# Gathers with a bound on the index in a sparse graph layer

**Profiler page.** The page is one execution under the profiler, slowest core; times in us unless marked ns, Lnnn a source line. Parts: engine busy times, 40 slices in busy tenths (PEclk is TensorE's granted clock), DMA queues, the critical chain, the costliest instruction groups (busy, mean ns, idle before and its releaser), DMA issues.

```text
span 311.3 us, 2893 instructions
## 1 busy us (share of the span) xinstructions
PE 167.6 (54%) x658; PEld 128.0 (41%) x658; DVE 250.2 (80%) x547; ACT 170.0 (55%) x193; POOL 123.7 (40%) x157
## 2 busy tenths in 40 slices
PE   1524632633629745375197886965647568556400
PEld 0413422422428544264175665743445356334200
DVE  1798499899899999789979989985019799999920
ACT  2468858868856689579656878782000222222230
POOL 5010110110527306105267756657777776551200
PEclk9999967567558995695687997978758899997855
DMA  7999999999999999999999999999533453342240
GB/s 230 414 414 424 413 416 418 412 418 408 411 410 410 403 416 416 397 421 417 393 421 400 401 409 397 406 362 356 176 108 104 115 166 97 118 136 67 67 135 5
DMA packets 36473, 97.35 MB, mean 313 GB/s; under 512 B 4067, under 2 KB 21094, under 8 KB 36454
## 3 DMA queue, kind: packets, MB, share of 16 engines
q1 hardware_dynamic: 27238, 80.36, 65.5%
q0 software_dynamic: 4608, 12.59, 12.5%
q10 hardware_dynamic: 4608, 4.20, 3.9%
HBM read 88.74 MB, written 8.39 MB: 312 GB/s over the span
## 4 chain that ended last, share of the span: by engine, by line
DMA 33%; DVE 27%; issue 16%; POOL 7%; ACT 5%; PE 5%; SPq 2%; ACTq 1%; DVEq 0%; POOLq 0%
DMA s_raw<-in_adj_dram 32%; DVE s_found L495 9%; POOL s_ring L442 6%; PE s_bank L328 4%; DVE s_z_bufs L603 3%; DVE s_stats L613 3%; ACT s_junk L283 3%; DVE s_z_bufs L611 3%; DVE s_z_bufs L608 3%; DVE s_spread L544 3%; SPq L220 2%; DVE s_reach L516 1%; DMA s_ring<-rows,s_lane_idx 1%; DVE s_stats L616 1%; ACTq L273 1%
## 5 line engine op out<-in xcount | busy, mean ns | idle before, releaser
L495 DVE FIND_INDEX8 s_found<-s_ones,s_raw 128x8 uint32<-128x1416 f32 (+1 forms) x96 | 150.7, 1581 | 0.0
L283 ACT ACTIVATE s_junk<-s_raw 128x4120 bf16<-128x4120 f32 x32 | 116.5, 3641 | 49.9 <-DMA s_raw<-in_adj_dram 49.9
L442 POOL DMA_INDIRECT s_ring<-rows,s_lane_idx x96 | 94.4, 984 | 31.3 <-issue 25.3
L328 PE MATMUL s_bank<-s_weights,s_x_cols 128*128 128x256 f32 x128 | 52.3, 580 | 70.8 <-ACT s_x_cols L260 47.3
L367 PE MATMUL s_bank<-s_ring,s_spread 128*128 128x256 f32 x192 | 65.9, 440 | 35.8 <-DVE s_spread L544 20.4
L328 PEld LDWEIGHTS s_bank<-s_weights,s_x_cols 128*128 128x128 f32 x128 | 36.6, 298 | 81.3 <-issue 69.0
L367 PEld LDWEIGHTS s_bank<-s_ring,s_spread 128*128 128x128 f32 x192 | 39.1, 215 | 52.2 <-DVE s_spread L544 31.7
L362 PE MATMUL s_bank<-s_acc,s_ident 128*128 128x256 f32 x160 | 54.5, 426 | 3.9 <-ACT s_acc L295 3.9
L451 POOL TENSOR_SCALAR s_deg<-s_sums 128x2 f32<-128x2 f32 x16 | 4.1, 255 | 118.7 <-ACT s_junk L283 118.7
L303 ACT ACTIVATE s_y_bufs<-s_z_bufs,s_stats 128x256 f32<-128x256 f32 x32 | 16.7, 590 | 60.1 <-DVE s_stats L625 60.1
L362 PEld LDWEIGHTS s_bank<-s_acc,s_ident 128*128 128x128 f32 x160 | 33.3, 214 | 9.5 <-ACT s_acc L295 4.4
(11 more groups left out here) (58 smaller groups left out, 98.7 us busy)
## 6 DMA issues: line engine op xcount, KB each, us to landing
s_raw<-in_adj_dram SPq DMA_DIRECT2D x64, 704.0 KB, 12.0
s_raw<-in_adj_dram SPq DMA_DIRECT2D x32, 640.0 KB, 9.7
s_x_early<-in_x_dram SPq DMA_DIRECT2D x8, 512.0 KB, 11.1
rows<-s_acc ACTq DMA_DIRECT2D x32, 128.0 KB, 7.1
out_dram<-s_y_bufs SPq DMA_DIRECT2D x16, 256.0 KB, 2.3
s_raw<-in_x_dram SPq DMA_DIRECT2D x1, 2048.0 KB, 18.3
s_ring<-rows,s_lane_idx POOLq DMA_INDIRECT x96, 5.8
s_raw<-in_x_dram SPq DMA_DIRECT2D x1, 1536.0 KB, 15.0
```

What stands on the lines that cost most here:

```text
L283: nc.scalar.activation(junk[:, :], raw[:, t % RAW, :], ACT.Abs, accum_out=sums[:, t:t + 1]).then_inc(sum_ok, 1)
L328: i = nc.tensor.matmul(h_banks[m % 2][:, v * C:(v + 1) * C], x_cols[:, m % 2, v * KC + k, :], weights[:, side, k, :], start=(k == 0), stop ...
L442: nc.gpsimd.indirect_dma_start(rows, None, tables[s], bass.IndirectOffsetOnAxis(ap=lane_idx[:, R * NS + s:R * NS + s + 1], axis=0)).then_i ...
L495: return nc.vector.max_index(found[:, t // BATCH % 2, t % BATCH, s, :], ones[:, 0:K], seg_cols(t, s, K))
```

**Starting point.**

| what | value |
|---|---|
| profiled execution, time / span | 312.76 / 311.3 us |
| busy: VectorE, ScalarE, TensorE, GpSimd | 250.2, 170.0, 167.6, 123.7 us |
| DMA moved | 97.35 MB, mean 313 GB/s |
| gathers on GpSimd, 96 | 94.4 us, mean 984 ns |
| gather, issue to landing | median 5.8 us |
| segment searches on VectorE, 96 | 150.7 us |
| mean granted TensorE clock | 0.802 of full speed |

**Reference program.**

```python
A = adj + jnp.eye(N)
deg = A.sum(axis=1)
dinv = jnp.where(deg > 0, jax.lax.rsqrt(deg), 0.0)
A = A * dinv[:, None] * dinv[None, :]
h = jnp.concatenate([x[:2048] @ weightr, x[2048:] @ weightd], axis=0)
out = leaky_relu(A @ h + bias, 0.01)
result = layernorm(x + out)
```

**Modification.** A gather gets a bound on the index, and a lane whose index is above it transfers nothing. The row of zeros at the end of each table goes, with the three stores that wrote it. The ring is zeroed once by GpSimd, behind the constants, and the first gather waits for that. `lane_row` is written later, after `lane_idx`: a lane with no entry gets 256 added to its row number, so that its column of `spread` is zero.

```diff
-    tables = [nc.dram_tensor(f"rows{s}", [WIDTHS[s] + 1, C], f32, kind="Internal").ap() for s in range(NS)]
+    tables = [nc.dram_tensor(f"rows{s}", [WIDTHS[s], C], f32, kind="Internal").ap() for s in range(NS)]
...
                     load_w(1, wd)
-                    sp.wait_ge(consts, N_CONSTS)
-                    for s in range(NS):
-                        sp.dma_start(tables[s][WIDTHS[s]:WIDTHS[s] + 1, :], zeros[:, :]).then_inc(zero_st, 16)
                     sp.dma_start(bias_rows[:, :], bias.partition_broadcast(P)).then_inc(bias_ld, 16)
...
-            nc.gpsimd.memset(zeros[:, :], 0.0).then_inc(consts, 1)
...
+            nc.gpsimd.memset(ring[:, :, :], 0.0).then_inc(ring_ok, 1)
...
                 if tables_seen == 0:
-                    pool.wait_ge(zero_st, 16 * NS)
+                    pool.wait_ge(ring_ok, 1)
...
                 nc.gpsimd.indirect_dma_start(
                     rows, None, tables[s],
-                    bass.IndirectOffsetOnAxis(ap=lane_idx[:, R * NS + s:R * NS + s + 1], axis=0)).then_inc(landed, 16)
+                    bass.IndirectOffsetOnAxis(ap=lane_idx[:, R * NS + s:R * NS + s + 1], axis=0),
+                    bounds_check=WIDTHS[s] - 1, oob_is_err=False).then_inc(landed, 16)
...
             def lanes_of(j):
                 dve.wait_ge(lane_ps, j + 1)
-                nc.vector.tensor_copy(lane_row[:, cells_of(j)], lane_cols[:, :, K + 2])
...
-                    nc.vector.tensor_reduce(lane_idx[:, cells_of(j)], mask[:, :, :], AX.X, ALU.add).then_inc(lane_ok, 1)
+                    then(nc.vector.tensor_reduce(lane_idx[:, cells_of(j)], mask[:, :, :], AX.X, ALU.add))
+                then(nc.vector.tensor_tensor(kk[:, :], lane_idx[:, cells_of(j)],
+                                             widths[:, :, :].rearrange("p b s -> p (b s)"), ALU.is_ge))
+                nc.vector.scalar_tensor_tensor(lane_row[:, cells_of(j)], kk[:, :], float(2 * P), lane_cols[:, :, K + 2],
+                                               ALU.mult, ALU.add).then_inc(lane_ok, 1)
```

More of the change, by code:

```diff
@@ L112, in sparse_path @@
     half_neg = sb("half_neg", [P, 4])
-    zeros = sb("zeros", [1, C])
     widths = sb("widths", [P, BATCH, NS])
@@ L145, in sparse_path @@
     w_ld = [sem(f"w_ld{k}") for k in range(2)]
-    bias_ld, zero_st = sem("bias_ld"), sem("zero_st")
+    bias_ld, ring_ok = sem("bias_ld"), sem("ring_ok")
     xl_ld = [sem(f"xl_ld{k}") for k in range(2)]
@@ L159, in sparse_path @@
     link, bad_ok, bad_ps, flag_ok = sem("link"), sem("bad_ok"), sem("bad_ps"), sem("flag_ok")
-    N_CONSTS = 14
+    N_CONSTS = 13
     GROUPS_END = [(2 * q, 2 * q + 1) for q in range(TILES // 4 - 1)] + [(TILES // 2 - 2,), (TILES // 2 - 1,)]
@@ L409, in _ @@
                            allow_small_or_imprecise_dtypes=True).then_inc(consts, 1)
-            nc.gpsimd.memset(zeros[:, :], 0.0).then_inc(consts, 1)
             nc.gpsimd.memset(half_neg[:, :], -0.5).then_inc(consts, 1)
-            pool.wait_ge(consts, 9)
+            pool.wait_ge(consts, 8)
             nc.gpsimd.affine_select(out=ident[:, :], in_=ident[:, :], compare_op=ALU.not_equal, fill=1.0, base=0,
@@ L418, in _ @@
                                     base=0, pattern=[[-1, P]], channel_multiplier=1).then_inc(consts, 1)
-            pool.wait_ge(consts, 12)
+            pool.wait_ge(consts, 11)
             nc.gpsimd.affine_select(out=minus_next[:, :], in_=minus_next[:, :], compare_op=ALU.not_equal, fill=-1.0,
```

**After the run.** The edit cost 0.82% of the run time.

The kernel got slower: 314.82 us (median of 6 runs, 314.53 to 316.52) beside 312.66 us before (median of 6). The ratio is 1.0082, with a 95% interval of 1.0056 to 1.0107, so 2.6 us were added. The profiled execution took 316.52 us, with a span of 314.8 us; it is the longest of the six, so what its trace shows is somewhat more than the usual loss. The mean granted TensorE clock was 0.759 in it, beside 0.802 in the profiled execution of the kernel before; over 29 executions of the kernel before that clock lay between 0.754 and 0.803 and the times between 311.68 and 314.01 us, so it does not account for the loss.

A forecast was written before the change was run, and what follows sets the result against it. DMA engines and VectorE bind in turn until about 206 us, GpSimd's gathers from 211 us, then VectorE is nearly always busy; 313.1 us less about 2 us net gain in the stream gives 311.0 us, range 304.5 to 317.5.

The forecast's parts named there:

- The saved bytes: In the adjacency stream: 56 gathers fetch some 2.4 MB less, 5.9 us of DMA time, not all to be had; about 2 us net.
- a DMA share of 1.03: While the adjacency streams, until about 206 us: the DMA engines bind, in turn with VectorE.
- VectorE's free time: In two stretches of the stream: VectorE had only 0.17 and 4.95 us free, so not all of the saving can be had.
- VectorE's new work: In each of eight batches: two small instructions for one and one more wait, some 0.4 us; 2.8 us for seven in the stream.
- The price of a gather: On GpSimd after the stream: 0.95 us an issue and 0.30 us of gap, unchanged, since it still works through 128 indices.
- this way to a longer time: At the end: comparing indices with the bound makes an issue 0.5 us longer; fourteen gathers add 7 us, about 319 us.
- 14 gathers ahead of the first ended row: On GpSimd from 211 us: four early and ten late gathers, one each 1.26 us, precede the first row that can be ended.
- The zeroing: On GpSimd, early: zeroing the ring comes when that engine waits anyway; no cost was put on it.

**Why the prediction was wrong.**

**The main cause.** A gain of 2 us was forecast and a loss of 2.6 us came: two costs on engines that had no time to give where the costs fell, and a saving that nothing could use. With the bound alone, every lane still fetched, the kernel took 313.34 us, 1.1 us (0.36%) more than before. With the two small VectorE instructions alone it took 314.67 us, 2.1 us (0.68%) more. With the zeroing alone it took 312.40 us, the same as before. Together the two costs make 3.2 us; the whole change measured 2.6 us, which their intervals allow. In three pairs of kernels that differ by the skipped lanes (and the zeroing) alone, the skipped third of the bytes gained nothing: 314.14 us with lanes skipped beside 313.34 us with all fetched, then 313.61 beside 313.41 us and 313.38 beside 313.12 us. All three pairs are without the two instructions; with them skipping was not measured apart. That 314.82 us lies within the stated range of 304.5 to 317.5 us is owed to its width, not to the reasoning.

**The saved bytes: the failed step.** The prediction took 2.4 MB less in the stream as 5.9 us of the transfers' time, held part of it back because VectorE had little time free, subtracted VectorE's additional work, and expected about 2 us of net gain. The size of the saving was right (8.56 MB gathered where it was 12.59 MB; in the stream 2.2 MB, since four of the 56 gathers counted there start behind it, from 211.26 us on). Its worth was not: no gain at all was measured. The step read a DMA share of 1.03 as transfers whose time can be had back. After the change the share is 1.02 while the rate fell from 407 to 395 GB/s from 31 to 212 us: the share stayed while the bytes went. Where the rate falls is seen in four windows, before and then after (the third busy time is VectorE's, the last number GB/s):

```profile
136.00:140.00 4.00, 2.51 (x21) 2.17 (x19) 4.00 (x8) 1.77 (x3) 0.00 (x0) 1.00 1.00 417
140.00:144.00 4.00, 0.81 (x2) 0.75 (x3) 3.90 (x9) 4.00 (x7) 1.03 (x3) 0.52 1.03 415
144.00:148.00 4.00, 3.46 (x11) 2.50 (x10) 4.00 (x7) 3.70 (x2) 3.09 (x4) 0.63 1.03 423
148.00:152.00 4.00, 0.00 (x0) 0.00 (x0) 4.00 (x7) 2.84 (x5) 0.74 (x1) 0.80 1.02 394
```

```profile
136.00:140.00 4.00, 4.00 (x28) 3.53 (x26) 4.00 (x6) 2.01 (x5) 0.00 (x0) 1.00 1.00 413
140.00:144.00 4.00, 0.29 (x2) 0.27 (x2) 3.83 (x11) 4.00 (x5) 0.64 (x2) 0.83 0.96 359
144.00:148.00 4.00, 4.00 (x12) 3.15 (x12) 4.00 (x5) 3.76 (x4) 2.99 (x4) 0.50 1.03 379
148.00:152.00 4.00, 0.37 (x2) 0.00 (x0) 4.00 (x7) 2.74 (x5) 1.43 (x2) 0.50 0.99 342
```

VectorE is busy throughout in both, 15.9 and 15.8 of 16 us, and a tile's buffer is loaded again only when VectorE has searched it and ScalarE has summed it. In the kernel before, each of the 29 loads that reuse a buffer starts 0.06 to 0.15 us behind the later of these two ends: 18 times VectorE's search, among them the loads of tiles 7 to 19 (counted from 0) in a row, and 11 times ScalarE's sum. Where the search is the later one, a tile that lands earlier starts no load earlier. In the kernel with skipping but without the added instructions, tile 16 could be summed 1.5 us earlier than before (106.78 beside 108.27 us), but VectorE searched it at 110.84 us where it had been 110.74 us, and the load that was to follow started at 112.54 us beside 112.44 us; two tiles later the lead was gone. And VectorE's free time, 4.95 us from 126 to 158 us, was no room for it: from 31 to 212 us VectorE waited for no tile in the kernel before, only for the first matmul of each batch's list of found entries (us, times, longest):

```profile
DVE s_start L510 <- PE s_bank L336: 13.8, 7, 4.3
```

That is the reading of the traces; that these waits alone kept the saving from showing, no run isolates.

**What paces the stream** was asked twice more. With 3.7 us less work for VectorE in the builds (only the first column of the early 0/1 matrices written), the last search started where it had (205.05 us beside 204.97 us with the bound alone), and VectorE's waits grew by 4.0 us. With the list's first matmul moved ahead on TensorE's queue, a wait of 12.8 us shrank to 0.7 us and other waits grew; VectorE ran 0.8 to 2.5 us ahead of the kernel before through nearly all of the stream, but ScalarE's sums did not, and the last search started at 205.29 us (three of the ten executions with this order took some 310.3 us; what was different in them no trace shows). Fetching a third less made no gain in either (313.61 beside 313.41 us, and 313.38 beside 313.12 us). So relieving transfers, VectorE or the list's wait singly, or the transfers with one of the two others, left the last search within 0.8 us of the kernel before. That transfers and engines bind in turn around three buffers, and that what one of them saves is waiting time before the next takes it up, fits all of this but is argued. That a fourth buffer for tiles would let the saving through was not tried. Nor is it settled why two added instructions cost 2.1 us alone but gave back only 0.7 us when taken out of the changed kernel; the intervals overlap.

**VectorE's new work: right, somewhat too dear.** The prediction put it at some 0.4 us a batch, 2.8 us for seven batches. The list step grew from 1.15 to 1.45 us, 0.30 us, so 2.1 us for seven, and the two instructions alone added 2.1 us (1.2 to 3.0 us). In the trace of the changed kernel the searches fall back by 0.32 to 0.34 us at each of the seven list steps, and the last one starts 2.07 us late.

**The price of a gather: taken as unchanged, and it was not.** The median gather went from 953 to 1006 ns with the bound alone and with the whole change alike, so this term, put at nothing because GpSimd works through as many indices as before, measured 1.1 us. The prediction named this way to a longer time, with 0.5 us a gather (its 311 us and 7 us make 318 us, not the 319 us that it gives); it was a tenth of that. It counted 14 gathers ahead of the first ended row. The gate further back matters more: the first of GpSimd's powers for the layer norm, which VectorE waits for, stands behind 26 gathers, and 26 x 0.053 = 1.4 us; with the bound alone it came 1.28 us later than before, though the first of the 26 started 0.37 us earlier, and the kernel took 1.1 us more.

**The zeroing: right that it costs nothing, but not for the reason given.** The prediction said that GpSimd waits then anyway. It does, but beside the memset of 7.78 us a VectorE instruction lasted 7.66 us and the first search started 6.4 us late (6.95 to 13.36 us); what made it free was that VectorE caught up within five tiles.

**What to carry to other kernels.**

In this kernel a transfer that was saved was worth nothing while the engine that frees its buffers was full as well: where two rates are both near full, look in the trace at what ends the wait before each load, and price a saving on one of them at nothing until a run shows otherwise. A few small instructions on a full engine were paid in full: 0.30 us in each of seven batches, and 2.1 us measured (1.2 to 3.0 us). Where many issues stand in a row ahead of a small result that others wait for, multiply the price of one by their number up to that result, not up to the first use.

**What the runs showed of the hardware.**

A bound on the index of a gather of 128 rows cost 53 ns of GpSimd's time (median 953 to 1006 ns), with no lane skipped or with a third of them. Skipped lanes left the packet count at 4608 and took their bytes (12.59 to 8.56 MB) and their share of the DMA engines (12.5% to 8.6%).

GpSimd's memset of 128 x 9216 float32 took 7.78 us, and a VectorE instruction on 128 x 12 elements, 0.20 us before, took 7.66 us and ended with it. The Trainium skill, in "SBUF — State Buffer", section "Who interferes with whom", says that a `tensor_scalar` in a two-port mode and GpSimd take a shared pair of ports by turns, and the one that comes second blocks for the whole instruction; the trace agrees: the memset started at 5.42 us, the `tensor_scalar` at 5.59 us, and they ended at 13.20 and 13.25 us. That this one ran in a two-port mode no trace shows. Whether VectorE's searches would have been held as well no run here shows, since none ran beside the memset.

The same skill, in "DMA: Bandwidth & Descriptors", section "Anatomy of one DMA — SWDGE (gpsimd) path", calls descriptor generation small and variable; each of these gathers held GpSimd for 0.95 us before the change, of which no trace shows how much is descriptor generation, and 26 of them stand in a row ahead of the first power.
